# Twelve zero-fill DMAs move from the sync queue to ScalarE's queue, ahead of ScalarE's first work

## The chip, the cores and the metric

The kernel runs on one core of a Trainium2 chip. A core has TensorE (PE, the matrix engine, writes PSUM), VectorE (DVE), ScalarE (ACT), GpSimd (POOL) and SyncE (SP), each with its own instruction stream in program order, and 16 DMA engines which all of them share. A DMA is started by an instruction in the stream of SP, ACT or POOL; in this kernel SP starts nearly all, ACT some loads at the start and the stores at the end, POOL the indirect ones. The metric is device microseconds of one launch: 2626.47 us, the median of three runs (2624.87 to 2628.91).

## The reference

The input is x, 2 sequences of 4096 tokens with 256 channels, in fp32.

```
xx = shift(x) - x                      # token before, minus token
m  = tanh((x + xx*maa_x) @ maa_w1)     # four mixes of 32
xw, xk, xv, xr = x + xx*(maa_* + m_* @ maa_w2)
r, k, v = xr@W_r, xk@W_k, xv@W_v
w  = exp(-exp(decay + tanh(xw@decay_w1)@decay_w2))
S_t = w_t*S_{t-1} + k_t v_t^T ;  y_t = r_t (S_{t-1} + u k_t v_t^T)   # 16 heads of 16
x1 = layernorm(x + layernorm(y)*g+b @ W_o)
# mixture of experts: 32 experts, top 2, 615 slots for each, 256 -> 1024 -> 256
xe[expert, slot] = x1 rows (zero where no token came);  ye = gelu(xe@w1+b1)@w2 + b2
out = layernorm(x1 + sum of the two weighted rows of ye)
```

The slots of an expert that no token takes are read like the others. So the DRAM tensor `expert_in_rows` (19680 rows of 261 floats: 256 channels and five fields) has to be set to zero before the first token row is scattered into it, and so have the spare rows at the head of the DRAM tensor `sums`.

## The kernel before, in words

There are three parts, each a block in which every engine has its own stream: `time_mix` (lines 94 to 1073), `experts` (1076 to 1320) and `last_norm` (1409 to 1515). The change lies in the first part.

`time_mix` cuts the 8192 tokens into 16 chunks of 512. Each chunk passes three stages. Stage A makes r, k, v, w of a chunk: PE transposes x (L448) and multiplies (L457 to L497), ACT takes the results out of PSUM (L851 to L890), DVE mixes (L673 to L698), POOL adds (L1026, L1031). The main stage is 16 steps of two multiplications (DVE L813) and two scans (DVE L820) each, on columns that PE spreads out of `v_stack` (L563). Stage C does the norms, the gate and the scatter. The function `body(i, ...)` interleaves the main stage of chunk i with stage A of chunk i+1 and stage C of chunk i-1. `chunks` (L407) first runs stage A of chunk 0 alone, then `body(0)` without a stage C, then `body(1)` and the rest. DVE's small instruction L667 (`keep_now`) opens each stage A, so its first occurrence is the start of stage A of chunk 0, the second the start of `body(0)`, the third the start of `body(1)`, and so on.

Ahead of it all there is a setup: 19 loads of weights, half of them from SP (L342), half from ACT (L835); DVE's clears, of which the first sets `y_tok` to zero and signals `s_zero` (L618); POOL's constant tables; then DVE's reordering of weights from L630 to L660, which waits for all loads (`s_w`).

SP's stream in order: the load of x for chunk 0 (L339), its weight loads (L342), the load of x for chunk 1 as soon as stage A of chunk 0 has transposed x (L377), the four copies `v_stack<-v_parts` of chunk 0 (L350, function `stack_v`, which waits for DVE's L693), then the twelve zero fills (L380 to L389) that read the zeroed tile `y_tok`, and then `chunk_io(0)`: the load of x for chunk 2 (L365) and the `v_stack` copies for chunk 1 (L350). PE waits for those before the first L563 of `body(1)` (L560), and for x before L448 (L443).

ACT's stream in order: its nine loads (L835), the waits of L836 to L838, and stage A of chunk 0, which begins with L851 and L857. Before ACT first writes `y_tok` again (L899, stage C of chunk 0), it waits for all fills (`s_fill`, L898), and POOL waits for them before its first scatter (L1049).

Of the kernel before, what the change touches and what calls it, by code (L numbers as in the profile page):

```python
# [24 lines left out]
P = 128  # L25
# [3 lines left out]
ROW_AT, WEIGHTS_AT, EXPERTS_AT, FIELDS = 0, 1, 3, 5  # L29


def stage_value(index, per_stage, within):

    return index * per_stage + within


def wait_from(eng, sem, value):

    if not isinstance(value, int) or value > 0:
        eng.wait_ge(sem, value)  # L40
# [48 lines left out]
def spare_rows(tokens, n_experts):  # L89

    return -(-expert_slots(tokens, n_experts) // P) * P


def time_mix(nc, x_rows, sums, xe_dram, maa_x, maa_w, maa_k, maa_v, maa_r, maa_w1, maa_w2, decay,
             decay_w1, decay_w2, faaaa, W_r, W_k, W_v, W_o, ln_g, ln_b, gate_w, gate_b, ident,
             first_loads):
    NTOK, C = x_rows.shape
# [20 lines left out]
    NSLOT = E * CAP  # L118
    SPARE = spare_rows(NTOK, E)
# [3 lines left out]
    with ExitStack() as ctx:  # L123
# [6 lines left out]
        def sem(name):  # L130
            return ctx.enter_context(nc.semaphore(name))
# [95 lines left out]
        s_zero = sem("s_zero")  # L227
        s_fill = sem("s_fill")
# [35 lines left out]
        zeros = y_tok[:].rearrange("p q c -> p (q c)")  # L264
# [27 lines left out]
        FQ = 15  # L292
        FILL = FQ * P
# [43 lines left out]
        @block.sync  # L337
        def _(sp):
            sp.dma_start(x_tok[:], x_rows[0:TC, :].rearrange("(q p) c -> p q c", p=P)).then_inc(x_loaded, 16)  # L339
            for to, of in loads[0::2]:  # L340

                sp.dma_start(to, of, allow_slow_non_contiguous=True).then_inc(s_w, 16)  # L342

            def stack_v(i, par):


                sp.wait_ge(v_low, stage_value(i, NH, NH))
                for part in range(2):
                    for g in range(2):
                        sp.dma_start(v_stack[part * (P // 2):(part + 1) * (P // 2), par, :, g, :].bitcast(F32),  # L350
                                     v_parts[g * (P // 2):(g + 1) * (P // 2), part, :, :].bitcast(F32)
                                     ).then_inc(v_stacked, 16)

            def chunk_io(i, par, do_a, do_c, more_x=True):
                if do_c:

                    wait_from(sp, c_drained, stage_value(i - 1, NCF, 0) if isinstance(i, int)
                              else stage_value(i, NCF, -NCF))
                    sp.dma_start(x_res[:], x_rows[bass.ds(i * TC - TC, TC), :].rearrange("(q p) c -> p q c", p=P)
                                 ).then_inc(res_loaded, 16)  # L360
                if do_a:
                    if more_x:

                        sp.wait_ge(a_full, stage_value(i + 1, NA, NH))
                        sp.dma_start(x_tok[:], x_rows[bass.ds(i * TC + 2 * TC, TC), :]  # L365
                                     .rearrange("(q p) c -> p q c", p=P)).then_inc(x_loaded, 16)
                    stack_v(i + 1, 1 - par)
                if do_c:
                    store_x1(i - 1)

            def store_x1(c):
                sp.wait_ge(normed, stage_value(c, 2 * TPC, 2 * TPC))
                sp.dma_start(sums[bass.ds(SPARE + c * TC, TC), :].rearrange("(q p) c -> p q c", p=P), x1
                             ).then_inc(x1_stored, 16)

            sp.wait_ge(a_full, NH)
            sp.dma_start(x_tok[:], x_rows[TC:2 * TC, :].rearrange("(q p) c -> p q c", p=P)).then_inc(x_loaded, 16)  # L377
            stack_v(0, 0)

            sp.wait_ge(s_zero, 1)  # L380
            for row in range(0, NSLOT, FILL):
                n = min(FILL, NSLOT - row)
                rows = xe_dram[row:row + n, :]
                sp.dma_start(rows.rearrange("(p q) c -> p q c", q=FQ),
                             zeros[0:n // FQ, None, 0:C + FIELDS].to_broadcast([n // FQ, FQ, C + FIELDS])
                             ).then_inc(s_fill, 16)

            sp.dma_start(sums[0:SPARE, :].rearrange("(p q) c -> p q c", p=P),
                         zeros[:, None, 0:C].to_broadcast([P, SPARE // P, C])).then_inc(s_fill, 16)  # L389
            chunk_io(0, 0, True, False)  # L390
            chunk_io(1, 1, True, True)
            chunk_io(2, 0, True, True)
            with sp.Fori(1, NCHUNK // 2 - 2) as n:
                chunk_io(2 * n + 1, 1, True, True)
                chunk_io(2 * n + 2, 0, True, True)
            chunk_io(NCHUNK - 3, 1, True, True)
            chunk_io(NCHUNK - 2, 0, True, True, False)
            first_loads(sp)
            chunk_io(NCHUNK - 1, 1, False, True)
            sp.wait_ge(c_drained, stage_value(NCHUNK - 1, NCF, 0))  # L400
            sp.dma_start(x_res[:], x_rows[NTOK - TC:NTOK, :]
                         .rearrange("(q p) c -> p q c", p=P)).then_inc(res_loaded, 16)
            store_x1(NCHUNK - 1)
            sp.wait_ge(x1_stored, 16 * NCHUNK)
# [428 lines left out]
        def _(act):  # L833
            for to, of in loads[1::2]:
                act.dma_start(to, of, allow_slow_non_contiguous=True).then_inc(s_w, 16)  # L835
            act.wait_ge(s_w, 16 * len(loads))  # L836
            act.wait_ge(wo_kept, 3 * NH)
            act.wait_ge(s_const, N_CONST)  # L838
# [704 lines left out]
```

## Time and profile before

| what | value |
|---|---|
| time, median of 3 runs | 2626.47 us |
| span of the profiled execution | 2630.3 us |
| DVE busy in the span | 1948.7 us (74%) |
| PE busy in the span | 1993.7 us (76%) |
| ACT busy in the span | 980.0 us (37%) |
| bytes moved by DMA | 209.08 MB, mean 79 GB/s |

The page gives no other time for the profiled execution; its span is the first to the last instruction. Busy shares are means over parts with different limits. The page's line of 40 slices (65.8 us each) shows that DMA is busiest in the second slice (9 tenths, 230 GB/s), while DVE is busy 9 tenths from slice 4 on and only 5 tenths in slice 3: the place the change touches is in the first three slices.

### The profile page before, as it was taken

To read this page: it belongs to the slowest core of one execution; us is meant where nothing else is said; L and a number is where in the kernel's file an instruction comes from. 1 tells how busy PE (TensorE), PEld (TensorE's weight loads), DVE (VectorE), ACT (ScalarE), POOL (GpSimd) and SP (SyncE) were. 2 spreads that over 40 slices of the span, in tenths; PEclk is the share of its full clock that TensorE was granted. 3 is DMA by queue.
4 is the path that set the end of the run, shared out by engine and by line. 5 is a ranking of instruction groups with operands and counts; after the bars stand their busy time and mean duration, and the time that the engine had idled before them with its cause. 6 is when DMAs were issued, how large, how long until landed. Compare 5 with 4: busy or idle time off the path is not lost. (4 is left out here: it accounts for less than half of the span.)

```text
span 2630.3 us, 34985 instructions
## 1 busy us (share of the span) xinstructions
PE 1993.7 (76%) x11174; PEld 1441.2 (55%) x11174; DVE 1948.7 (74%) x3235; ACT 980.0 (37%) x1663; POOL 1340.5 (51%) x762
## 2 busy tenths in 40 slices
PE   5646777777677777776765389999999999999930
PEld 2213333333233333333332289999998989999930
DVE  4959999999999999999999256566555556555514
ACT  2113323333233233332232154555444444444415
POOL 3625656656655666666665325554444445445440
PEclk9878988898889888988886589999999999999975
DMA  3941112201110111111110145454444445444427
GB/s 90 230 98 54 27 34 56 57 24 48 40 55 24 46 37 54 32 37 36 43 54 15 35 128 115 123 128 108 102 114 100 106 107 117 107 109 111 97 22 257
DMA packets 221672, 209.08 MB, mean 79 GB/s; under 512 B 61916, under 2 KB 201312, under 8 KB 221600
## 3 DMA queue, kind: packets, MB, share of 16 engines
q1 hardware_dynamic: 133200, 164.29, 22.4%
q0 software_dynamic: 77824, 34.89, 8.5%
q10 hardware_dynamic: 10576, 9.13, 1.0%
q8 instruction: 23, 0.38, 0.1%
q14 instruction: 49, 0.40, 0.0%
HBM read 118.65 MB, written 75.24 MB: 74 GB/s over the span
## 5 line engine op out<-in xcount | busy, mean ns | idle before, releaser
L1040 POOL TENSOR_TENSOR prod<-S,rT 128x2048 f32<-128x2048 f32 x128 | 537.9, 4203 | 311.5 <-DVE S L820 310.3
L820 DVE TENSOR_TENSOR_SCAN S<-wT,S,vb 128x512 f32<-128x512 f32 x512 | 624.9, 1262 | 0.0
L1314 POOL DMA_INDIRECT sums<-ye,sum_at x160 | 352.6, 2204 | 517.0 <-DMA sums<-ye,sum_at 347.2
L1249 PE MATMUL down<-w_parts,h_parts 128*128 128x256 f32 (+1 forms) x3840 | 484.8, 288 | 47.3 <-DVE ye L1394 47.0
L1249 PEld LDWEIGHTS down<-w_parts,h_parts 128*128 128x128 f32 (+1 forms) x3840 | 476.2, 190 | 53.0 <-DVE ye L1394 50.1
L1233 PE MATMUL up<-x_parts,w_parts 128*128 128x308 f32 x3072 | 464.7, 308 | 1.5 <-DVE x_parts L1342 1.5
L1233 PEld LDWEIGHTS up<-x_parts,w_parts 128*128 128x128 f32 x3072 | 440.0, 189 | 2.0 <-issue 1.8
L563 PE MATMUL vb<-v_stack,pick_v 128*128 128x512 f32 x512 | 217.1, 510 | 257.5 <-DVE S L820 218.9
L1284 ACT ACTIVATE h_full<-up,b_now 128x616 f32<-128x616 f32 x256 | 198.4, 775 | 495.3 <-PE up L1233 435.2
L1385 DVE TENSOR_TENSOR h_parts<-h_full,h_parts 128x616 fp32r<-128x616 f32 x256 | 210.3, 822 | 207.5 <-ACT h_parts L1284 197.5
L813 DVE TENSOR_TENSOR vb<-vb,kT 128x512 f32<-128x512 f32 x512 | 327.8, 685 | 33.6 <-PE vb L563 32.8
L563 PEld LDWEIGHTS vb<-v_stack,pick_v 128*128 128x128 f32 x512 | 92.6, 213 | 360.9 <-DVE S L820 285.7
L1306 POOL TENSOR_TENSOR ye<-ye,weight 128x256 f32<-128x256 f32 (+1 forms) x160 | 240.7, 1505 | 53.6 <-DVE ye L1394 53.6
L1026 POOL TENSOR_TENSOR xm<-xm,xT 128x512 f32<-128x512 f32 x128 | 144.6, 1142 | 233.9 <-DVE xm L682 233.9
L1284 ACT ACTIVATE h_parts<-up,b_now 128x616 fp32r<-128x616 f32 x256 | 196.4, 767 | 0.0
L1053 POOL DMA_INDIRECT expert_in_rows<-x_row,put_slot x128 | 133.1, 1040 | 93.3 <-DVE put_slot L799 54.4
L573 PE MATMUL ypsum<-prod,sum_y 128*32 128x512 f32 x1024 | 156.7, 688 | 25.9 <-ACT y_sum L945 19.8
L1394 DVE TENSOR_TENSOR ye<-down,b_sb 128x256 f32<-128x256 f32 (+1 forms) x160 | 67.6, 423 | 127.1 <-PE down L1249 124.2
L470 PE MATMUL pa<-hid_parts,maa_w_sb 128*128 128x512 f32 x384 | 129.2, 448 | 25.9 <-DVE hid_parts L687 22.5
L470 PEld LDWEIGHTS pa<-hid_parts,maa_w_sb 128*128 128x128 f32 x384 | 70.5, 198 | 76.0 <-DVE hid_parts L687 29.0
L682 DVE SCALAR_TENSOR_TENSOR xm<-pa,mu,xx 128x512 f32<-128x512 f32 x128 | 92.5, 735 | 11.8 <-PE pa L470 11.7
L939 ACT ACTIVATE carry<-S 128x4 f32<-128x4 f32 x128 | 26.0, 203 | 194.3 <-DVE S L820 194.3
(168 smaller groups left out, 2505.7 us busy)
## 6 DMA issues: line engine op xcount, KB each, us to landing
w_raw<-in_L_ffn_w_dram SPq DMA_DIRECT2D x64, 1024.0 KB
expert_in_rows<-y_tok SPq DMA_DIRECT2D x10, 1957.5 KB, 28.0
xe<-expert_in_rows SPq DMA_DIRECT2D x32, 522.0 KB
v_stack<-v_parts SPq DMA_DIRECT2D x64, 256.0 KB, 4.5
x_tok<-in_L_attn_x_dram SPq DMA_DIRECT2D x16, 512.0 KB
x_res<-in_L_attn_x_dram SPq DMA_DIRECT2D x16, 512.0 KB, 3.5
sums<-x_row SPq DMA_DIRECT2D x16, 512.0 KB, 2.9
rows<-sums SPq DMA_DIRECT2D x16, 512.0 KB, 6.0
```

Source lines behind the costliest of these rows:

```text
L470: last = pe.matmul(pa_of(f"m{n}{h}"), w2_sb[:, wp, f, h * P:(h + 1) * P], hid_parts[:, hp, :], start=k == 0, stop=k == 2)
L563: pe.matmul(vb[:, p % 2, g, :], pick_v[:, j % JG, :], v_stack[:, par, half, j // JG, :], start=True, stop=True).then_inc(vb_full, 1)
L573: last = pe.matmul(ypsum[32 * g:32 * g + 32, :], sum_y[:, jj, :], prod[:, q % 2, g, :], start=jj == 0, stop=False)
L813: dve.tensor_tensor(vb[:, p % 2, g, :], vb[:, p % 2, g, :], kT[:, par, half, :], ALU.mult).then_inc(kv_done, 1)
L820: dve.tensor_tensor_scan(line[:, 1:TC + 1], wT[:, par, half, :], vb[:, p % 2, g, :], line[:, 0:1], ALU.mult, ALU.add).then_inc(scanned, 1)
L1040: pool.tensor_tensor(prod[:, q % 2], S[:, q % RING, :, 0:TC], rT[:, par, half, None, :].to_broadcast([P, QUAD, TC]), ALU.mult).then_inc(pr ...
L1233: last = pe.matmul(up[:, f % 2, half, 0:HC], w1_parts[:, par, wp, k, f * P:(f + 1) * P], x_parts[:, par, xp, k, half * HC:(half + 1) * HC] ...
L1249: last = pe.matmul(down[0:m, (par * TILES + t) % 2, 0:C], h_parts[:, hp, f, t * P:t * P + m], w2_parts[:, par, wp, f, :], start=(f, n) == ...
L1284: act.activation(out.rearrange("p (a b) -> p a b", a=2), up[:, f % 2, :, 0:HC], ACT.Gelu, bias=b1_now[:, par, f:f + 1]).then_inc(gelu_done, 1)
L1306: pool.tensor_tensor(ye[0:m, par, t, :], ye[0:m, par, t, :], weight[0:m, par, t:t + 1].to_broadcast([m, C]), ALU.mult).then_inc(y_weighed, 1)
L1314: pool.indirect_dma_start(out=sums[:, :], out_offset=bass.IndirectOffsetOnAxis(ap=sum_at[0:m, par, t:t + 1], axis=0), in_=ye[0:m, par, t, ...
L1385: dve.tensor_tensor(h_parts[:, 1, f, :], h_full[:, f % 2, :], h_parts[:, 0, f, :].bitcast(F32), ALU.subtract).then_inc(h_low, 1)
```

## The change

The wait on `s_zero` and the twelve fills leave SP's stream, where they stood behind `stack_v(0, 0)` and ahead of `chunk_io(0, ...)`, and are put into ACT's stream, behind its nine loads and ahead of the wait for all loads. Sizes, source, destination and semaphores are the same.

```diff
             stack_v(0, 0)
 
-            sp.wait_ge(s_zero, 1)
-            for row in range(0, NSLOT, FILL):
-                n = min(FILL, NSLOT - row)
-                rows = xe_dram[row:row + n, :]
-                sp.dma_start(rows.rearrange("(p q) c -> p q c", q=FQ),
-                             zeros[0:n // FQ, None, 0:C + FIELDS].to_broadcast([n // FQ, FQ, C + FIELDS])
-                             ).then_inc(s_fill, 16)
-
-            sp.dma_start(sums[0:SPARE, :].rearrange("(p q) c -> p q c", p=P),
-                         zeros[:, None, 0:C].to_broadcast([P, SPARE // P, C])).then_inc(s_fill, 16)
             chunk_io(0, 0, True, False)
...
             for to, of in loads[1::2]:
                 act.dma_start(to, of, allow_slow_non_contiguous=True).then_inc(s_w, 16)
+            act.wait_ge(s_zero, 1)
+            for row in range(0, NSLOT, FILL):
+                n = min(FILL, NSLOT - row)
+                rows = xe_dram[row:row + n, :]
+                act.dma_start(rows.rearrange("(p q) c -> p q c", q=FQ),
+                             zeros[0:n // FQ, None, 0:C + FIELDS].to_broadcast([n // FQ, FQ, C + FIELDS])
+                             ).then_inc(s_fill, 16)
+
+            act.dma_start(sums[0:SPARE, :].rearrange("(p q) c -> p q c", p=P),
+                         zeros[:, None, 0:C].to_broadcast([P, SPARE // P, C])).then_inc(s_fill, 16)
             act.wait_ge(s_w, 16 * len(loads))
```

## Rows read from the trace of the kernel before

**Rows 1.** Waits, 100 to 165 us: who waited for whom, total, times, longest.

```profile
PE vb L563 <- DMA v_stack<-v_parts: 37.5, 1, 37.5
DVE vb L813 <- PE vb L563: 32.8, 1, 32.8
```

**Rows 2.** Timeline of DVE, starts of the bodies: start us, us, instruction.

```profile
22.25 0.15 DVE L667 TENSOR_SCALAR keep_now<-keep 128x1 f32<-128x1 f32 x1
...
59.50 0.14 DVE L667 TENSOR_SCALAR keep_now<-keep 128x1 f32<-128x1 f32 x1
...
127.77 0.14 DVE L667 TENSOR_SCALAR keep_now<-keep 128x1 f32<-128x1 f32 x1
160.66 1.30 DVE L813 TENSOR_TENSOR vb<-vb,kT 128x512 f32<-128x512 f32 x2 [32.76 <-PE vb L563]
...
252.40 0.14 DVE L667 TENSOR_SCALAR keep_now<-keep 128x1 f32<-128x1 f32 x1
...
341.86 0.14 DVE L667 TENSOR_SCALAR keep_now<-keep 128x1 f32 x1
...
1290.32 0.14 DVE L667 TENSOR_SCALAR keep_now<-keep 128x1 f32 x1
```

**Rows 3.** Timeline of SP's queue, fills (L384, L388) and what follows.

```profile
53.05 0.87 SPq L384 DMA_DIRECT2D expert_in_rows<-y_tok  x1
53.97 3.52 SPq L384 DMA_DIRECT2D expert_in_rows<-y_tok  x1
57.53 7.65 SPq L384 DMA_DIRECT2D expert_in_rows<-y_tok  x1
65.22 8.93 SPq L384 DMA_DIRECT2D expert_in_rows<-y_tok  x1
74.20 9.76 SPq L384 DMA_DIRECT2D expert_in_rows<-y_tok  x1
...
137.17 2.27 SPq L388 DMA_DIRECT2D sums<-y_tok  x1
139.49 3.01 SPq L365 DMA_DIRECT2D x_tok<-in_L_attn_x_dram  x1
142.54 5.23 SPq L350 DMA_DIRECT2D v_stack<-v_parts  x4
```

**Rows 4.** Timeline of DVE: the last L693 of chunk 1, in body(0).

```profile
104.08 0.68 DVE L693 TENSOR_TENSOR v_parts<-v_full,v_parts 128x512 fp32r<-128x512 f32 x1
```

**Rows 5.** Timeline of ACT: its last load, and its first work.

```profile
5.18 0.46 ACTq L835 DMA_DIRECT2D xm<-in_L_attn_ln_g_dram  x1
22.50 1.28 ACT L851 ACT_TABLE_LOAD   x1 [22.50 <-DVE keep_now L667]
```

**Rows 6.** DMA issues: what, queue, count, KB each, median us to landing.

```profile
expert_in_rows<-y_tok SPq DMA_DIRECT2D x10, 1957.5 KB, 28.0
...
sums<-y_tok SPq DMA_DIRECT2D x1, 640.0 KB, 14.3
expert_in_rows<-y_tok SPq DMA_DIRECT2D x1, 489.4 KB, 20.9
```

**Rows 7.** Windows: us, busy of PE, PEld, DVE, ACT, POOL, granted clock, DMA share, GB/s.

```profile
5.70:12.00 6.30, 0.22 (x1) 0.22 (x2) 0.37 (x4) 0.00 (x0) 5.01 (x14) 1.00 0.78 221
...
22.00:30.00 8.00, 6.62 (x14) 3.70 (x15) 1.59 (x3) 2.67 (x4) 0.00 (x0) 1.00 0.20 66
50.00:53.00 3.00, 2.86 (x7) 0.91 (x7) 0.65 (x1) 1.98 (x3) 1.82 (x2) 1.00 0.59 122
53.00:57.00 4.00, 3.60 (x9) 1.15 (x7) 0.00 (x0) 2.22 (x6) 1.92 (x2) 1.00 1.01 250
57.00:65.00 8.00, 4.79 (x19) 2.93 (x19) 6.80 (x10) 1.39 (x3) 0.61 (x1) 0.96 1.11 228
65.00:138.00 73.00, 45.91 (x143) 17.69 (x141) 62.25 (x73) 12.63 (x33) 44.83 (x18) 0.85 1.11 230
138.00:140.00 2.00, 0.00 (x0) 0.00 (x0) 0.00 (x0) 0.00 (x0) 0.00 (x0) 0.50 1.09 249
```

**Rows 8.** Windows: stage A of chunk 0, body(0), and the highest rate.

```profile
22.50:59.50 37.00, 32.37 (x80) 14.77 (x81) 10.36 (x15) 12.05 (x21) 11.39 (x10) 1.00 0.28 68
59.50:127.80 68.30, 48.82 (x156) 19.47 (x154) 67.64 (x81) 13.72 (x35) 41.13 (x18) 0.91 1.11 229
57.00:59.00 2.00, 1.38 (x5) 0.75 (x5) 0.80 (x2) 0.00 (x0) 0.61 (x1) 1.00 1.11 264
```

**Rows 9.** Timeline of DVE: the clear of the zero tile, and the wait for the loads.

```profile
1.11 0.91 DVE L618 MEMSET y_tok<- 128x1024 f32 x1 [1.11 <-PEq L1532]
...
11.63 0.37 DVE L630 COPY wv_sb<-xm 128x256 f32<-128x256 f32 x1 [8.43 <-DMA xm<-in_L_attn_ln_b_dram]
```

**Rows 10.** Windows of PE alone: us, busy, granted clock, DMA share, GB/s.

```profile
158.00:161.00 3.00, 1.24 (x3) 0.50 0.12 28
161.00:163.00 2.00, 2.00 (x10) 0.50 0.00 0
163.00:165.00 2.00, 2.00 (x14) 0.93 0.00 0
```

**Rows 11.** Timeline of PE: the same line in stage A of chunks 0 and 2.

```profile
25.31 3.75 PE L457 MATMUL pa<-xT,maa_w_sb 128*128 128x512 f32 x4 [0.91 <-ACT xT L857]
...
165.30 1.96 PE L457 MATMUL pa<-xT,maa_w_sb 128*128 128x512 f32 x4 [0.20 <-issue]
```

## The prediction

> **What bounds the kernel now.** I read the waits first, sorted by their longest single one. Early in the run one pair stands out: PE's spread matmul L563 waits 37.5 us once for the copies into `v_stack`, and DVE behind it 32.8 us [rows 1]. The timeline of DVE places this wait: `body(0)` ends at 127.77, but the first multiplication of `body(1)` starts only at 160.66 [rows 2]. SP's queue tells why. The `v_stack` copies of chunk 1 were ready to go at 104.76, when DVE's last L693 ended [rows 4], but SP issued them at 142.54, because it was held by the twelve fills from 53.05 to 139.44 [rows 3]. Then they still had to land behind the rest of the fills. So the kernel pays about 33 us for the fills where they stand. Nothing else of them is on the path: `body(0)`, which runs beside them, has DVE busy 67.64 of 68.30 us [rows 8], so DVE sets its length. Chunk by chunk the chain is handed on without a gap afterwards (a body takes 89.46 us from 252.40 to 341.86, and 86.49 us in the mean of the twelve from 252.40 to 1290.32 [rows 2]), and all later parts start when `time_mix` ends. What moves `body(2)` moves the end by as much.
>
> **How long the fills hold a queue.** The rows of the single fills are the heart of the matter [rows 3]. The first takes 0.87 us, the second 3.52, the third 7.65, and the fourth and fifth 8.93 and 9.76. All have the same shape and 1957.5 KB [rows 6]. So it isn't the work of issuing that costs 9 us, or the first would cost it too: the queue accepts about two fills' worth, and then the issuing engine is held until the DMA engines have moved one on. 1957.5 KB (2.00 MB) at 230 GB/s is 8.7 us, and the DMA share stands at 1.11 all the while [rows 7]. The holding is set by bytes, and the bytes don't change.
>
> The Trainium skill ("Perfetto Trace Analysis", section "What 'DMA-bound' means") reads the window of a DMA instruction as descriptor generation, not data movement. By that rule ACT would be held for the same 86.4 us as SP was, whatever else moves. The first row at 0.87 us for the same shape disagrees; by the rule the sum below would end near its lower bound.
>
> **The change, step by step.**
>
> *SP's stream gets free.* It loses 86.4 us (53.05 to 139.44). The load of x for chunk 2 then goes out when `body(0)` has transposed x of chunk 1, and the `v_stack` copies of chunk 1 go out right behind L693, which lies 127.77 - 104.76 = 23 us ahead of the end of `body(0)` [rows 2, 4]. The fills will have landed by then (below). The wait of 32.9 us between 127.77 and 160.66 goes entirely.
>
> *ACT's stream gets the fills ahead of its first work.* ACT's last load ends its issue at 5.64 [rows 5]. `s_zero` comes from DVE's first clear, which ends at 2.02 [rows 9], so this wait costs nothing. Then come the twelve fills. Behind them on ACT stand all waits and the drains of stage A of chunk 0, which ACT started at 22.50 [rows 5]. PE cannot go past its two transposed halves of x until ACT empties them, and DVE and POOL wait for both.
>
> When is ACT free? The lower way: the same 86.4 us, so 5.64 + 86.4 = 92.1. By bytes: when SP was freed at 139.44, there had moved 19.97 MB since 53.0: 4 x 250 + 8 x 228 + 73 x 230 + 1.44 x 249 (us times GB/s, in thousands of bytes) [rows 7]. About 0.68 MB of it were the rest of the first `v_stack` copies (1.05 MB, less the 3 x 122 = 0.37 MB that moved from 50 to 53). So 19.3 MB of the fills' 21.2 MB (10 x 1957.5 + 489.4 + 640 KB [rows 6]) must have moved before the last issue is through. In the new place they share the DMA engines with the rest of the loads (6.3 us x 221 = 1.39 MB) and the load of x for chunk 1 (8 x 66 = 0.53 MB) [rows 7]. That is 21.2 MB at 19.97 MB / 86.4 us = 231 GB/s, 91.8 us, so 97.4. I take 96, nearer to the sum of bytes, since that is what the single rows follow. An upper bound: no fill gets a quick start and all eleven take 9.76 us, with 2.3 for the last: 5.6 + 109.7 = 115.3.
>
> *The shift.* ACT starts at 96 in place of 22.5, 73.5 us later. The setup on DVE and PE (11.63 to 22.25 [rows 2, 9]) waits for the loads, which now share the DMA engines with fills. It has 74 us of room, so this costs nothing; if that cover were gone, it would be a rival (below). PE's clock: after the long wait in the trace before, PE comes back at a granted clock of 0.50 (1.2 GHz) and has 0.93 between 163 and 165 [rows 10]. But stage A of chunk 0 already starts with slow matmuls: L457 takes 3.75 us for four there and 1.96 in chunk 2 [rows 11], so the new start after a still longer idle time adds 0 to 3 us. I take 0.
>
> *The sum.* `body(1)` would be reached at 127.77 + 73.5 = 201.3. It then runs like `body(2)`, 89.5 us, with no fresh start of PE, so it ends at 290.8; before, it ended at 252.40 [rows 2]. The end moves by +38.4 us. The same by parts: +73.5 from the shift, -32.9 from the wait, -2.3 as `body(1)` took 91.7 from 160.66. Bounds: with 92.1 and a body of 86.5 us, 127.77 + 69.6 + 86.5 - 252.40 = +31.5; with 115.3 and 91.7, +59.9. The profiled span of 2630.3 would become 2668.7. The median of the runs is 3.8 us below that span, and I carry the difference: 2626.5 + 38.4 = 2664.9 us.
>
> The waits for `s_fill` (ACT L898, POOL L1049) come in `body(1)`, when the fills have been in DRAM for about 90 us. They cost nothing, as before.
>
> **Rivals.**
>
> A. *ACT is not held.* This is the outcome if a queue takes all twelve issues without waiting, as ACT's last load does with 0.46 us [rows 5]. The fills would move under the setup and under stage A of chunk 0, ACT would start at 22.5, and only the gain would be left: `body(1)` from 127.77 to 217.3, which is -35.1 us, so 2591 us. For it speaks the first fill with 0.87 us; against it the nine that follow the second. The Trainium skill ("DMA: Bandwidth & Descriptors", section "Issuing engines are not separate DMA queues") says that starting a DMA is usually short against the DMA itself; by that ACT would be held hardly at all and this rival would come true. The rows of SP's queue speak against it. Chance 0.05.
>
> B. *The fills move faster early.* The highest rate beside fills is 264 GB/s [rows 8]. At that 21.2 MB take 80.3 us, ACT is free at 85.9, the shift is 63.4, and the end moves by +28.4: 2655 us. Against it: 73 us at 230 with the same packets. Chance 0.07. For no change at all, ACT would have to be free at about 58, which no rate in the trace gives; chance 0.01.
>
> C. *The loads starve beside the fills.* If the last weight came only when the fills have landed, at 96 + 14.3 = 110.3 [rows 6], the setup of 10.6 us would follow and ACT would start at 121, a shift of 98.4: +63.3, so 2690 us. It decides from the point at which the loads land later than about 85. The fills and SP's loads stand in different queues, and the loads are all in by 11.63 now, 6 us after ACT's last one was issued [rows 5, 9], so a slowdown of more than tenfold is needed. Chance 0.04.
>
> D. *PE stays at its lower clock level through stage A of chunk 0.* PE is busy 32.37 us there [rows 8]; about 26 of them (all but the first groups, slow already) could double: up to +26, 2691 us. Rows 10 speak against it. Chance 0.05.
>
> **How the numbers follow.** The forecast has 0.78, with its own range from 2658 to 2680. B lies below it, C and D above, A far below. The range that should hold 8 in 10 is 2648 to 2684: it takes in B and the upper part of the likeliest case, and leaves out A, C and most of D. A measurement of this kernel tells 0.2% (5.3 us) from no change. Faster by more than that: 0.05 (A). Within it: 0.01. Slower: 0.94 (the forecast, B, C, D).
>
> **What would show each step.** In the new trace, ACT's queue should have twelve fills from 5.6 to about 96, the first two short and the rest around 9 us; ACT's first table load (L851) near 96 and DVE's second `keep_now` near 133; no wait at the start of `body(1)`, near 201; the third `keep_now` after it, near 291, 38 later than before; everything behind it moved by the same. The prediction is wrong if ACT's fills take well under 8 us each, if ACT's first work waits for DVE rather than for its own queue (C), or if a new wait stands at the start of `body(1)`.

## The result, and the profile after

The changed kernel takes 2666.97 us (median of 4 runs, 2659.06 to 2669.2) against 2625.67 us of the kernel before on the same chip. The ratio is 1.0149, 95% interval 1.0116 to 1.0182: slower by 41 us between the medians, with 30 to 48 us in the interval. The forecast was 2664.9, the range 2648 to 2684.

The first view is the timeline of ACT's queue after the change: start, duration, instruction. It answers to [rows 3] and [rows 5].

```profile
5.98 0.67 ACTq L830 DMA_DIRECT2D expert_in_rows<-y_tok  x1
6.69 3.95 ACTq L830 DMA_DIRECT2D expert_in_rows<-y_tok  x1
10.67 8.80 ACTq L830 DMA_DIRECT2D expert_in_rows<-y_tok  x1
19.50 9.11 ACTq L830 DMA_DIRECT2D expert_in_rows<-y_tok  x1
28.63 10.76 ACTq L830 DMA_DIRECT2D expert_in_rows<-y_tok  x1
...
92.32 2.20 ACTq L834 DMA_DIRECT2D sums<-y_tok  x1
94.68 1.28 ACT L851 ACT_TABLE_LOAD   x1 [94.68 <-issue]
```

The pattern is that of SP before: one short issue, one of 4 us, then 9 us each. ACT's first work starts at 94.68 instead of 22.50, and its releaser is "issue": the profile shows no other engine or transfer that it waited for, and its own queue was busy with the fills until 94.52. Who stands behind it is seen in the waits of the first 250 us (engine, line, releaser, total, times, longest):

```profile
ACT L851 <- issue: 94.7, 1, 94.7
DVE xx L663 <- ACT xT L857: 73.8, 2, 72.3
...
PE pa L447 <- ACT xT L857: 70.3, 1, 70.3
```

DVE and PE wait 72 and 70 us for ACT's first drains. The timeline of DVE shows the starts of the bodies, as in [rows 2], with the first instruction that waits for loads, as in [rows 9], on top:

```profile
14.44 0.67 DVE L620 COPY wv_sb<-xm 128x256 f32<-128x256 f32 x2 [2.73 <-DMA xm<-in_L_attn_ln_b_dram]
...
25.00 0.15 DVE L657 TENSOR_SCALAR keep_now<-keep 128x1 f32<-128x1 f32 x1
...
131.66 0.14 DVE L657 TENSOR_SCALAR keep_now<-keep 128x1 f32<-128x1 f32 x1
...
199.95 0.14 DVE L657 TENSOR_SCALAR keep_now<-keep 128x1 f32<-128x1 f32 x1
200.01 1.28 DVE L803 TENSOR_TENSOR vb<-vb,kT 128x512 f32<-128x512 f32 x2
...
288.16 0.14 DVE L657 TENSOR_SCALAR keep_now<-keep 128x1 f32<-128x1 f32 x1
```

`body(0)` starts 72.2 us later (131.66 against 59.50). The wait at the start of `body(1)` is gone: L803 follows `keep_now` at once. `body(2)` starts at 288.16 against 252.40, +35.8 us. SP's stream, the one made free, does what it should:

```profile
121.98 3.22 SPq L350 DMA_DIRECT2D v_stack<-v_parts  x4
132.84 0.37 SPq L365 DMA_DIRECT2D x_tok<-in_L_attn_x_dram  x1
176.96 3.12 SPq L350 DMA_DIRECT2D v_stack<-v_parts  x4
```

The copies for chunk 1 are issued at 176.96, 23 us before `body(1)` needs them. The fills' rate is in the windows (us, busy of PE, PEld, DVE, ACT, POOL, granted clock, DMA share, GB/s), as in [rows 7]:

```profile
12.00:30.00 18.00, 4.00 (x12) 2.74 (x12) 8.40 (x24) 0.00 (x0) 0.00 (x0) 1.00 1.11 220
30.00:94.00 64.00, 0.00 (x0) 0.00 (x0) 0.00 (x0) 0.00 (x0) 0.00 (x0) 1.00 1.11 235
```

For 64 us no engine computes anything: the core only waits for zeros to be moved. The profiled execution is the fastest of the four: its span is 2657.3 us, 27 above that of before, though `body(2)` starts 35.8 later. Most of the difference lies in the experts' part: from the first to the last start of L1284 it takes 972.4 us here (1565.0 to 2537.4) and 979.8 in the trace of before (1530.1 to 2509.9), far from anything the change touches. From the start of `body(2)` to the end, the traces of all runs below took between 2357 and 2393 us, and the kernel before itself 2378 and 2357 in its two traces. So below, the start of `body(2)` is the fine measure of the change and the timed ratio the rough one; that a shift of `body(2)` reaches the end in full holds only within this scatter.

### The profile page after: what moved, and what is told of

Same layout as the page of the kernel before. It is cut to its first block and busy times, and to the rows that moved or that the text cites. A ratio compares the mean times of both kernels' runs of the same rounds, so it can differ in the third digit from the quotient of the medians.

```text
span 2657.3 us, 34985 instructions
## 1 busy us (share of the span) xinstructions
PE 1992.9 (75%) x11174; PEld 1441.9 (54%) x11174; DVE 1944.3 (73%) x3235; ACT 979.2 (37%) x1663; POOL 1341.3 (50%) x762
## 5 line engine op out<-in xcount | busy, mean ns | idle before, releaser
L1284 ACT ACTIVATE h_full<-up,b_now 128x616 f32<-128x616 f32 x256 | 198.4, 775 | 488.8 <-PE up L1233 488.3
L803 DVE TENSOR_TENSOR vb<-vb,kT 128x512 f32<-128x512 f32 x512 | 327.6, 685 | 0.9 <-issue 0.9
L1284 ACT ACTIVATE h_parts<-up,b_now 128x616 fp32r<-128x616 f32 x256 | 196.4, 767 | 0.0
L447 PE MATMUL pa<-xT,maa_w_sb 128*128 128x512 f32 x64 | 53.4, 986 | 70.4 <-ACT xT L857 70.3
## 6 DMA issues: line engine op xcount, KB each, us to landing
expert_in_rows<-y_tok ACTq DMA_DIRECT2D x10, 1957.5 KB, 28.1
```

The costliest lines, as they stand in the source:

```text
L803: dve.tensor_tensor(vb[:, p % 2, g, :], vb[:, p % 2, g, :], kT[:, par, half, :], ALU.mult).then_inc(kv_done, 1)
L1284: act.activation(out.rearrange("p (a b) -> p a b", a=2), up[:, f % 2, :, 0:HC], ACT.Gelu, bias=b1_now[:, par, f:f + 1]).then_inc(gelu_done, 1)
```

## The experiments

The experiments ran on four chips. On three of them the fills moved at 204 to 212 GB/s over long stretches instead of 230; on the fourth (five fills on POOL) at 233. Each timed ratio is against runs of the kernel before on the same chip. Microseconds beside a ratio are the ratio times the median of the kernel before. The functions `fill(eng, k)` below issue fill k of twelve (0 to 9 of 1957.5 KB, 10 of 489.4, 11 the spare rows of `sums`); `FILLS` is 12.

**The kernel before, against itself.**

> The kernel before, unchanged, timed against itself on this chip, for a trace from the same chip as the runs beside it. Every theory expects no difference: ratio 1 within its interval, and the start of body(1) near 160 us if the DMA engines move fills at 230 GB/s, up to 8 us later if they move them at 207 as on the chip of the last runs.

The ratio was 1.0037, interval 1.0006 to 1.0069, for two identical kernels. So a ratio within some 0.4% of 1 is no finding, and an interval somewhat understates the scatter. The trace has fills at 209 GB/s, SP held to 146.85, `body(1)` starting at 168.95 and `body(2)` at 260.75:

```profile
144.46 2.39 SPq L388 DMA_DIRECT2D sums<-y_tok  x1
146.90 3.13 SPq L365 DMA_DIRECT2D x_tok<-in_L_attn_x_dram  x1
...
168.95 1.30 DVE L813 TENSOR_TENSOR vb<-vb,kT 128x512 f32<-128x512 f32 x2 [41.23 <-PE vb L563]
```

The wait is 41.2 us here and 32.8 in [rows 1]: it is longer in the trace with the slower fills.

**The changed kernel again.**

> The changed kernel again, on the chip of the runs beside it. If the DMA engines move fills at 207 to 210 GB/s there (as in the last two sets) and the hold goes by bytes, ACT is held to about 103 us instead of 94.5 and body(2) starts near 297; but SP's hold in the kernel before grows as well, by 8 us, so the difference between the two stays near +36 to +42 us. If the hold were the work of issuing, ACT would be free at 94.5 on any chip.

Fills went at 204 GB/s (50 to 90 us) and ACT was held to 105.16:

```profile
102.49 2.67 ACTq L834 DMA_DIRECT2D sums<-y_tok  x1
105.32 1.28 ACT L851 ACT_TABLE_LOAD   x1 [105.32 <-issue]
```

`body(2)` started at 298.87, 38.1 after that of the kernel before at 209 GB/s; the ratio was 1.0137 (1.0073 to 1.0201). The forecast from the hold going by bytes was 103 and 297; a hold made of issuing would have ended at 94.5. The same instructions held ACT 88.5 us at 231 to 235 GB/s and 99.4 us at 204 to 211: the hold follows the pace at which the DMA engines move the fills.

**Two fills on ACT, ten on SP.**

The edit against the changed kernel, cut (`...`); SP keeps fills 2 to 11 at the old place:

```diff
             stack_v(0, 0)
 
+            sp.wait_ge(s_zero, 1)
+            for k in range(2, FILLS):
+                fill(sp, k)
             chunk_io(0, 0, True, False)
...
             act.wait_ge(s_zero, 1)
-            for row in range(0, NSLOT, FILL):
...
+            for k in range(2):
+                fill(act, k)
             act.wait_ge(s_w, 16 * len(loads))
```

> Only the first two of the twelve fills go to ACT (behind its loads, ahead of its first work); the other ten stay where they were on SP. Theory (an issue is short while the queue has room, and beyond about two fills the engine is held until bytes have moved): ACT's two issues take 0.7 and 4 us, ACT is through at about 11 us, before DVE's setup lets it start anyway; the loads come 2.8 us later, as in the changed kernel. SP is free two fills (17.5 us) earlier, body(1) starts near 145 in place of 160.7: about -15 us, 2610 us. Rival (every issue of this shape costs its engine 8 to 9 us): ACT's two issues take 17 us and ACT starts near 25. Rival (the loads, not ACT's hold, made the changed kernel slow): the start of body(0) moves by much more than 3 us.

ACT was through after 4.79 us, at 10.75, and began at 26.14, still waiting for DVE's setup, which the later loads had pushed back by 3.6 us. SP was free at 131.6, `body(1)` began at 153.11 and `body(2)` at 244.91. The ratio was 0.9929 (0.9903 to 0.9956), 19 us faster. Against the kernel before at the like rate `body(2)` is 15.8 earlier, as expected; the 145 for `body(1)` was reckoned at 230 GB/s and missed by 8. The two issues themselves cost ACT nothing, since it waited for DVE's setup anyway. But the loads that landed later beside them moved the start of `body(0)` by 3.2 us (62.73 against 59.50), which here was hidden by the wait left at `body(1)`. In the changed kernel ACT's third issue ends at 19.50 and its fourth at 28.63, with the setup through at 25.15: ACT's hold reaches past the setup only from the fourth fill on.

**Six on ACT, six on SP** (the same edit with 6 for 2).

> Six fills on ACT ahead of its first work, six on SP at the old place. Theory (the cost is ACT's hold, the gain is the wait at body(1), both by bytes): ACT is held to 48 to 53 us, the start shifts by 26 to 31 us, SP is through with its six before the copies of chunk 1 are ready, body(1) starts near 156 without a wait and body(2) near 244, against 252.4 before: about -8 us. Rival (any fill ahead of ACT's first work costs more than it gives, for another reason than ACT's hold): slower than before. Rival (the wait at body(1) stays): DVE waits there for more than 5 us.

ACT was held to 51.75, `body(1)` began at 157.95 without a wait, `body(2)` at 246.10. The ratio was 0.9962 (0.9937 to 0.9988), about as far from 1 as that of the identical kernels, so the times alone don't show a gain. The traces do up to `body(2)`, which starts 14.7 us earlier than in the kernel before on the same chip (260.75); behind it the profiled execution of this run lost more than that again and took 2631.15 us, against 2619.90. What is clear is that the wait had gone already with half the fills. The gain is limited to the wait, while in the changed kernel each further full fill holds ACT 8.5 to 9.1 us (9.8 to 10.4 in the second trace). From six to twelve fills, ACT's hold only adds time.

**The changed kernel with long runs.** The form of the fills changes inside `fill(eng, k)`, which ACT calls for all twelve (cut):

```diff
+            # as before in bytes, but in runs of 783 floats: 80 x 82 x 783 = 19680 x 261
...
+            q0, q1 = 8 * k, min(8 * k + 8, 82)
+            dest = xe_dram.rearrange("r c -> (r c)").rearrange("(p q c) -> p q c", p=80, q=82)
+            eng.dma_start(dest[:, q0:q1, :], zeros[0:80, None, 0:783].to_broadcast([80, q1 - q0, 783])
+                          ).then_inc(s_fill, 16)
```

> The changed kernel with all twelve fills on ACT, the same bytes in the same number of DMAs, but in contiguous runs of 783 floats (3132 bytes) on 80 partitions in place of 261 floats (1044 bytes) on 128. Theory that the hold is set by bytes at 230 GB/s: ACT is held about 88 us again and the time stays near 2667 us (+41). Rival that it is set by the number of runs: a third of them, the hold falls to somewhere between 30 and 60 us and the kernel lands between 2610 and 2640 us. Rival that fewer source partitions make it slower: hold over 95 us, above 2675 us.

ACT was held 83.6 us (5.95 to 89.55) and `body(2)` began at 282.88; the ratio was 1.0061 (1.0024 to 1.0098), with runs from 2626 to 2666 us, so the ratio is weak. The forecast of the hold (about 88) came near, that of the time (+41) did not: +16 by the ratio, and `body(2)` 22 us later than in the kernel before at 209 GB/s. A third of the runs doesn't bring a third of the hold, so the rival of a fixed price for each run falls. But it is no pure count of bytes either: 232 to 252 GB/s from 30 us on, at a DMA share of 0.89 to 0.94, where the short runs moved 204 to 235 at 1.11. The form is worth about 5 us against the changed kernel's 88.5, and about 16 against the 99.4 at 204 to 211 GB/s. This edit changes two things, the length of the runs and the number of source partitions (80 for 128), and no run tells them apart.

The single issues show a second difference:

```profile
5.95 0.67 ACTq L342 DMA_DIRECT2D expert_in_rows<-y_tok  x1
6.65 0.71 ACTq L342 DMA_DIRECT2D expert_in_rows<-y_tok  x1
...
11.63 15.60 ACTq L342 DMA_DIRECT2D expert_in_rows<-y_tok  x1
27.26 14.93 ACTq L342 DMA_DIRECT2D expert_in_rows<-y_tok  x1
```

Four fills of the same bytes are through within 5.7 us, the fifth is the first long hold; in short runs it was the third. So the room of a queue isn't a number of bytes, as "about two fills' worth" may suggest.

**One fill at a time on ACT.** Three in stage A of chunk 0, then one at every second step of `body(0)`. The first `if` stands in ACT's `stage_a`, the others in its `body`; the loop on SP is gone (cut).

```diff
+            FILL_A = [1, 2, 11]
...
+                if isinstance(i, int) and i == 0 and s in FILL_A:
+                    act.wait_ge(s_zero, 1)
+                    fill(act, FILL_A.index(s))
...
+                    if isinstance(i, int) and i == 0 and p % 2 == 0:
+                        fill(act, len(FILL_A) + p // 2)
+                    if isinstance(i, int) and i == 0 and p == NPAIR - 1:
+                        for k in range(len(FILL_A) + NPAIR // 2, FILLS):
+                            fill(act, k)
```

> All twelve fills on ACT, but one at a time: three inside stage A of chunk 0 (behind the drains of x, behind hid, behind dw) and one at every second step of body(0), the spare rows of sums at its end. SP's stream has none. Theory (an issue is short while the queue has room): each issue takes 0.7 to 4 us of ACT, which has the room in body(0); stage A of chunk 0 grows by at most 3 us, the wait at the start of body(1) is gone: -30 to -35 us, 2591 to 2596 us. Rival (each issue costs 8 to 9 us of the engine's time wherever it stands): body(0) grows from 68 us to 85 or more and stage A by 20, and the kernel comes out at 2630 us or above.

```profile
65.83 0.54 ACTq L343 DMA_DIRECT2D expert_in_rows<-y_tok  x1
71.61 0.54 ACTq L343 DMA_DIRECT2D expert_in_rows<-y_tok  x1
81.46 0.54 ACTq L343 DMA_DIRECT2D expert_in_rows<-y_tok  x1
...
115.77 0.54 ACTq L343 DMA_DIRECT2D expert_in_rows<-y_tok  x1
119.61 2.56 ACTq L343 DMA_DIRECT2D expert_in_rows<-y_tok  x1
123.46 8.46 ACTq L343 DMA_DIRECT2D expert_in_rows<-y_tok  x1
```

This settles it: the same DMA, on the same queue, issued with room in the queue, costs ACT 0.54 us. Where three follow each other within 8 us, the third costs 8.46 again. `body(1)` began at 131.5 without a wait and `body(2)` at 219.67; the ratio was 0.9865 (0.9821 to 0.9908), 36 us faster. `body(0)` took 71.4 us instead of 68.3, and most of that stands at its start, where DVE waited behind PE for the `v_stack` copies of chunk 0:

```profile
DVE vb L816 <- PE vb L566: 2.7, 1, 2.7
```

**Paced more evenly** (`FILL_A = [1, 2, 11, 24]`, none at the end of `body(0)`).

> As the paced run, with one more fill in stage A of chunk 0 (behind the drains of r), so that every later fill comes one place earlier and the two small ones come last; no issue at the end of body(0) finds the queue full. Theory: the 8.5 and 2.3 us holds at 123 to 134 us of the paced run go, and with them the 3 us by which body(0) grew: -33 to -36 us against before, body(1) near 128 to 129. Rival (the added issue in stage A delays v_stack of chunk 0 or x, since they share the DMA engines): stage A grows by 2 us or more and the gain over the paced run is lost.

The holds near the end shrank to 4.64 and 2.03 us, but `body(1)` still began at 131.7, `body(2)` at 219.18; the ratio was 0.9887 (0.9835 to 0.9939). So those holds weren't what made `body(0)` longer: counted from its first multiplication, `body(0)` took 68.5 us in the paced run and 68.9 here. What cost 3 us in the paced run was mostly the wait at its start, and it grew a little:

```profile
DVE vb L816 <- PE vb L566: 3.7, 1, 3.7
PE vb L566 <- DMA v_stack<-v_parts: 3.6, 1, 3.6
```

The copies for chunk 0 ran on SP's queue, but beside ACT's fills on the same DMA engines. The rival had the right cause, in part: stage A of chunk 0 itself did not grow (36.7 us, 37.9 in the paced run), but the wait behind it did, and nothing was won.

**Paced evenly, in long runs.**

> As the evenly paced run, with the fills in runs of 783 floats (the form that moved at about 255 GB/s where the short runs moved at 207 to 230). Theory: the DMA engines clear each fill sooner, so the copies of v_stack for chunk 0 meet a smaller backlog and the 3.7 us wait at the start of body(0) shrinks or goes; body(1) starts at 128 to 130 in place of 131.7, about -37 us against before. Rival (that wait comes from sharing the engines with a fill in flight, not from backlog): it stays near 3.7 us and nothing is won over the evenly paced run.

The fills landed 13.3 us after issue (median) instead of 18.9, every fill of `expert_in_rows` cost ACT 0.32 to 0.39 us, the wait at `body(0)` was gone, which speaks against the rival, `body(1)` began at 128.0 and `body(2)` at 216.31. The ratio was 0.9819 (0.9757 to 0.9880).

**Split on SP, none on ACT.** Two behind the load of x for chunk 1, seven behind `stack_v(0, 0)`, three behind `chunk_io(0)`.

```diff
+            for k in range(2):
+                fill(sp, k)
             stack_v(0, 0)
+            for k in range(2, 9):
+                fill(sp, k)
             chunk_io(0, 0, True, False)
+            for k in range(9, FILLS):
+                fill(sp, k)
```

> All twelve fills stay on SP, but in three groups: two behind the load of x for chunk 1 (SP is idle there), seven behind the v_stack copies of chunk 0, and three behind chunk_io(0), that is behind the load of x for chunk 2 and the v_stack copies of chunk 1. Theory (the cost before was only that SP reached chunk_io(0) late): SP is free of the first nine by 100 to 105 us, the copies of chunk 1 land before body(0) ends, the fills have all landed by about 140, before ACT's first write to y_tok near 144: -30 to -35 us, 2591 to 2596 us. Rival (the copies queue behind fills still in the DMA engines): body(1) starts 3 to 10 us late, 2595 to 2605 us. Rival (the wait for all fills becomes the new wait): ACT's y_tok write waits and part of the gain goes, 2600 to 2615 us.

The first rival came true: the load of x for chunk 2 found the queue full and was held 10.56 us from 106.24, the copies went out at 116.85, and `body(1)` started at 134.47 after a wait of 5.7 us. The copies were late at SP's queue already, and took their time behind fills as well. `body(2)` began at 226.15; the ratio was 0.9847 (0.9822 to 0.9872).

**Split on SP, in long runs** (two, six and four fills).

> All fills on SP in long runs, two behind the load of x for chunk 1, six behind the v_stack copies of chunk 0, four behind chunk_io(0). ACT issues none. Theory (the 5.7 us that body(1) still waited in the first split came from a full queue at 106 us): SP is free by about 90, the load of x for chunk 2 and the copies of chunk 1 are issued without being held, body(1) starts at 128 without a wait, -35 to -38 us against before. Rival (the last four fills end after ACT's first write to y_tok): ACT waits there and gives back 5 us or more.

```profile
53.31 31.43 SPq L342 DMA_DIRECT2D expert_in_rows<-y_tok  x6
84.79 2.88 SPq L376 DMA_DIRECT2D x_tok<-in_L_attn_x_dram  x1
104.94 3.32 SPq L361 DMA_DIRECT2D v_stack<-v_parts  x4
```

SP is free at 84.74, the copies go out right when DVE is ready with them, and the timeline of DVE has no gap:

```profile
127.93 0.14 DVE L674 TENSOR_SCALAR keep_now<-keep 128x1 f32<-128x1 f32 x1
127.99 1.28 DVE L820 TENSOR_TENSOR vb<-vb,kT 128x512 f32<-128x512 f32 x2
...
216.18 0.14 DVE L674 TENSOR_SCALAR keep_now<-keep 128x1 f32<-128x1 f32 x1
```

`body(2)` starts 36.2 us earlier than in [rows 2], the ratio is 0.9830 (0.9771 to 0.9889), 2586.74 us against 2633.73. Six long fills held SP for 31.4 us here, where the first six short ones of the run before took 43.2: 270 GB/s at a DMA share of 0.99 between 55 and 85 us. This and the paced version in long runs beat both kernels and can't be told apart. What the change was after is to be had without ScalarE.

**All on POOL, and five on POOL.**

> All twelve fills on POOL's queue, behind its constant tables and ahead of its first work (POOL is idle from 11.6 to 34.9 us). Theory (whoever issues them is held until bytes have moved, whatever the engine): POOL is held to about 100 us or more, stage A of chunk 0 waits for its additions, and the kernel is 20 to 40 us slower than before. Rival (POOL's queue takes all twelve at the price of making the descriptors, 1 to 2 us each): POOL is free at 24 to 36 us, nothing waits for it, the wait at body(1) is gone and the kernel is 30 us faster.

POOL issued eight fills in 10 us and then was held for 72:

```profile
11.72 9.98 POOL L343 DMA_DIRECT2D expert_in_rows<-y_tok  x8
93.83 3.07 POOL L343 DMA_DIRECT2D expert_in_rows<-y_tok  x3 [72.13 <-issue]
96.46 1.32 POOL L337 DMA_DIRECT2D sums<-y_tok  x1
```

PE waited 59.9 us for POOL's addition L1032. `body(2)` began at 281.63; the ratio was 1.0090 (1.0062 to 1.0118), 24 us slower. All three issuing engines are held by such a series, but POOL's queue only after eight.

> Five fills on POOL behind its constant tables (counted on a semaphore of their own), seven on SP at the old place. POOL took eight issues in 10 us in the earlier run before it was held for 72. Theory (POOL's queue has room for eight of these, SP's and ACT's for two): POOL takes the five in 6 to 8 us and is free before its first addition at 34.9; SP, with five fills fewer, is free near 100 to 110 and the wait at body(1) falls to below 12 us: -20 to -30 us against before. Rival (POOL is held as soon as others share the DMA engines): stage A of chunk 0 grows by 10 us or more. Cost seen by both: the v_stack copies of chunk 0 share the engines with fills and body(0) starts 2 to 5 us late.

POOL was through after 6.32 us, at 18.0, long before its first addition. SP was free at 101.9, `body(0)` waited 3.1 us for its `v_stack` copies, `body(1)` began at 133.9 without a wait of its own, `body(2)` at 222.22. The ratio was 0.9910 (0.9878 to 0.9941), 24 us faster, as expected. The fills moved at 233 GB/s here, near the 230 of [rows 7], so the body starts compare with [rows 2].

## Why the prediction was right

*The hold.* The forecast was ACT free at 96, between 92.1 (the same 86.4 us) and 97.4 (the sum of bytes); it was free at 94.5, midway. So this number alone doesn't choose between a hold made of issuing and one made by moving. The later runs do: 0.54 us for the same instruction when paced, and 88.5 against 99.4 us at two rates. The prediction's "the holding is set by bytes" is right for fills of one form. In long runs the same bytes held ACT 83.6 us, and the queue took four instead of two, so it is the pace of the DMA engines, which depends on the form too.

*The shift.* 73.5 predicted, 72.2 measured at the start of `body(0)`. PE's start cost nothing extra: four L447 took 3.75 us, as the same matmuls in [rows 11], and from ACT's first work to `body(0)` it took 36.98 us, 37.00 before.

*The setup's cover.* The loads came 2.8 us later (14.44 against 11.63) and the setup ended at 25.15. As predicted this lay under ACT's hold. Where ACT's hold ended before the setup, with two fills on it, the cover was gone and ACT began 3.6 us later.

*The wait.* It went entirely, as forecast.

*`body(1)`.* 88.2 us where 89.5 was taken from `body(2)` of before. With the shift this makes the start of `body(2)` 288.2, forecast 290.8: +35.8 for +38.4. Both terms came out 1.3 us short. The median moved by 41.3 for a forecast of 38.4 (2664.9 against 2666.97); why it is 5 us above the trace isn't settled, since only the fastest run has one, but the scatter behind `body(2)` is wider than that. That the median came within 2.1 us of the forecast is in part luck. The prediction also took 0.2% as what tells a difference from none; the identical kernels later differed by 0.37%.

*The rivals.* A (ACT not held) is false for twelve in a row; with two, and with most of the paced ones, ACT is hardly held. B (faster fills) didn't occur in the changed kernel; the later chips moved them at 204 to 212 and at 233 GB/s. C (starved loads) wanted the loads behind all fills, at 110.3; they were in at 14.44. D (PE at its lower level) left no trace: the granted clock was 1.00 from 94.7 to 131.7 us. The statement of the Trainium skill ("DMA: Bandwidth & Descriptors", section "Issuing engines are not separate DMA queues") that starting a DMA is usually short against the DMA holds in these runs for the first one or two of such fills on ACT, and fails from the third on in short runs: 8.80 us for an issue, where moving a fill takes 8.7 us at 230 GB/s.

What the prediction didn't see is how near a large gain was. Moving the fills was worth 36 us at the start of `body(2)` (216.18 against 252.40); only the place was wrong.

## What to carry to other kernels

An issue of a DMA is cheap only while its queue has room; past that the issuing engine stands still until the DMA engines have moved one of those ahead. So a long series of transfers belongs on an engine with nothing urgent behind it, cut around its urgent transfers, or spread so that each finds room. Look also at what else shares the DMA engines: the loads beside two fills, and the `v_stack` copies beside paced ones, came about 3 us late. Read the durations of single issues: a short first, then equal long ones, is a full queue, and the long ones are the price that moves along with the series to whatever engine gets it.

## What the runs showed of the hardware that was not expected

- The room of a queue differs: on SP and ACT the third fill of 1957.5 KB in a row was already held about 8 us, on POOL eight passed in 9.98 us before a hold of 72 us. In long runs, at the same bytes, four passed on ACT within 5.7 us before a hold of 15.60 us, and on SP, in the split run with long runs, three before one of 7.74.
- The same fills moved at 230 to 235 GB/s in the first comparison and at 233 on a later chip, but at 204 to 212 on three others, at the same DMA share of 1.11 to 1.12. Both the wait of the kernel before (32.8 or 41.2 us) and the hold of the changed one (88.5 or 99.4) follow this. Why the rates differ is open.
- Runs of 3132 bytes from 80 partitions, in place of 1044 from 128, moved at 232 to 252 GB/s with a DMA share of 0.89 to 0.94 on ACT (from 30 us on), and at 270 with 0.99 on SP. A paced fill landed after 13.3 instead of 18.9 us (medians). Which of the two differences does it, no run shows.
